# A two-block transformer kernel on eight cores: a norm moved into the next section, scans reordered, weight splits held back, second products three steps behind

## What was changed

- The buffers `x1` and `f2` of the layers are kept for the sections after them, and serve there in place of buffers of the same size.
- In a turn of a layer the second products run three steps behind the first ones, in place of two. The rings of buffers keep their sizes.
- The last norm of tile B (gelu, sum, transposes, statistics, scale, transposes back) leaves the layers' end with its fillers. It stands now in the experts' section, step by step beside tile A's norm. The attended sum of tile B follows it, after the first choice of gates.
- In the gated attention, GpSimd begins to split the routed part's weights only when `kh` is done. ScalarE makes their high parts later. VectorE scans the decay first and its inverse second, each as soon as its own input is there, and multiplies q in after `kh`. The filler ahead of `kh` has 24 transposes in place of 100.
- In the routed part the first two banks of first products are filled expert by expert, both banks with one expert before the next.

```diff
+    m.x1 = ctx.enter_context(nc.sbuf_tensor("x1", [P, 2, KC, T], F32))
+    m.f2 = ctx.enter_context(nc.sbuf_tensor("f2", [P, KC, T], F32))
...
-        x1, f2 = sb("x1", [P, 2, KC, T]), sb("f2", [P, KC, T])
+        x1, f2 = m.x1, m.f2
...
+        BEHIND = 3
...
-            norm_b(LAYERS - 1, len(WINDOW_TILES) - 1)
...
-            gelu_f2(LAYERS - 1, len(WINDOW_TILES) - 1)
-            evac_norm_b(LAYERS - 1, len(WINDOW_TILES) - 1)
...
-                for n in range(FC + 2):
+                for n in range(FC + BEHIND):
                     if n < FC:
                         first_product(n)
-                    if n >= 2:
-                        second_product(n - 2)
+                    if n >= BEHIND:
+                        second_product(n - BEHIND)
...
-            keep_busy(pe, ps, 4, ident, 12)
-            tokens_b(LAYERS - 1, len(WINDOW_TILES) - 1)
-            keep_busy(pe, ps, 4, ident, 28)
-            channels_b(LAYERS - 1, len(WINDOW_TILES) - 1)
-            keep_busy(pe, ps, 4, ident, 14)
...
-            last = len(WINDOW_TILES) - 1
-            sum_b(LAYERS - 1, last)
-            measure_b(LAYERS - 1, last)
-            norm_b(LAYERS - 1, last)
...
+            pool.wait_ge(s["close_var"], 1)
+            deviation(pool, m, m.rstd_b, m.veps_b, T).then_inc(s["close_rs"], 1)
...
+            for c in range(KC):
+                e = act.activation(m.f2[:, c], ps[:, 2 + c, :], ACT.Gelu_apprx_tanh, bias=last_of("b2", c))
+            e.then_inc(s["f2_s"], 1)
             for n in range(SPLIT_FIRST):
                 for k in range(2):
                     high(n, k)
             normal(A)
+            act.wait_ge(s["close_back"], 1)
+            for c in range(KC):
+                e = act.activation(xcur[:, c, HALO:WIN], ps[:, 6 + c, :], ACT.Identity, bias=last_of("ln2_b", c), scale=last_of("ln2_s", c))
+            e.then_inc(s["close_s"], 1)
             logits_out(A)
...
             tokens(A)
-            keep_busy(pe, ps, 0, ident, 22)
+            keep_busy(pe, ps, 0, ident, 8)
+            pe.wait_ge(s["y2_s"], 1)
+            to_tokens(pe, ps, 6, m.f2, T, ident).then_inc(s["close_tr"], 1)
+            keep_busy(pe, ps, 0, ident, 8)
+            pe.wait_ge(s["f2_s"], 1)
             channels(A)
             keep_busy(pe, ps, 0, ident, 15)
+            pe.wait_ge(s["close_nm"], 1)
+            to_channels(pe, ps, 6, close_rows, T, ident).then_inc(s["close_back"], 1)
             pe.wait_ge(s["wg_s"], 1)
             logit_product(A)
...
             dve.wait_ge(m.xt_in, 16)
             attended(A)
-            attended(B)
+            dve.wait_ge(s["f2_s"], 1)
+            dve.tensor_tensor(m.f2[:], m.f2[:], m.x1[:, 1], ALU.add).then_inc(s["y2_s"], 1)
             measure(A)
+            dve.wait_ge(s["close_tr"], 1)
+            statistics(dve, ps, 6, T, s["close_st"], s["close_ag"], s["close_var"], 1, m.stats_b, m.mv_b, m.veps_b, 1e-6)
             normal(A)
+            dve.wait_ge(s["close_rs"], 1)
+            normalise(dve, ps, 6, T, close_rows, m.mv_b, m.rstd_b).then_inc(s["close_nm"], 1)
             normal_rest(A)
             for n in range(SPLIT_FIRST):
                 low(dve, n, 0).then_inc(s["split_first"], 1)
...
                     if c == 0:
                         if n == 0:
                             choice(A)
+                            dve.wait_ge(s["close_s"], 1)
+                            attended(B)
                         if n == 5:
                             normal_rest(B)
...
+            pool.wait_ge(s["kh_s"], 1)
             for p in range(WF_PIECES):
+                if p == WF_FIRST:
+                    pool.wait_ge(s["var2"], 1)
+                    deviation(pool, m, m.rstd_b, m.veps_b, T).then_inc(s["rs2"], 1)
                 pool.wait_ge(s["wf_hi"], p + 1)
                 pool.tensor_tensor(m.wf_low[p], m.wf_raw[p], m.wf_h[:, p * WF_PIECE:(p + 1) * WF_PIECE].bitcast(F32), ALU.subtract).then_inc(s["wf_lo"], 1)
-            pool.wait_ge(s["var2"], 1)
-            deviation(pool, m, m.rstd_b, m.veps_b, T).then_inc(s["rs2"], 1)
...
             high(0)
-            high(1)
             act.wait_ge(s["k_mm"], 1)
             act.activation(f[:], ps[:, 4:6, :], ACT.Sigmoid).then_inc(s["f_s"], 1)
             act.wait_ge(s["f_s"], 1)
...
             for b in range(0, NB, 2):
                 e = act.activation(vt[:, b:b + 2].rearrange("p b d -> p (b d)"), ps[:, 6 + b // 2, :], ACT.Identity)
             e.then_inc(s["v_s"], 1)
+            high(1)
             high(2)
-            high(3)
             act.wait_ge(s["kt_mm"], 1)
             for b in range(0, NB, 2):
                 e = act.activation(ktok[:, b:b + 2].rearrange("p b d -> p (b d)"), ps[:, 6 + b // 2, :], ACT.Identity)
             e.then_inc(s["ktok_s"], 1)
+            high(3)
             high(4)
...
-            keep_busy(pe, ps, 2, ident, 100)
+            keep_busy(pe, ps, 2, ident, 24)
...
+            def scans(k, out, done):
+                dve.tensor_copy(first_steps(starts[:, k]), first_steps(a[:, k])).then_inc(s["first_s"], 1)
+                dve.wait_ge(s["first_s"], k + 1)
+                dve.memset(first_steps(a[:, k]), 0.0).then_inc(s["zero_s"], 1)
+                dve.wait_ge(s["zero_s"], k + 1)
+                for c in range(KC):
+                    e = dve.tensor_tensor_scan(out[:, c], a[:, k, c], starts[:, k, c], 0.0, ALU.mult, ALU.add)
+                e.then_inc(done, 1)
+
+            dve.wait_ge(s["starts_s"], 1)
+            dve.wait_ge(s["a_s"], 1)
+            scans(0, pp, s["pp_s"])
             dve.wait_ge(s["inv_s"], 1)
             dve.tensor_scalar(a[:, 1], a[:, 1], 1.0, None, ALU.add).then_inc(s["plus_s"], 1)
+            dve.tensor_scalar(f[:], f[:], -1.0, 1.0, ALU.mult, ALU.add).then_inc(s["kk_s"], 1)
             dve.wait_ge(s["plus_s"], 1)
-            dve.wait_ge(s["starts_s"], 1)
-
-            dve.tensor_copy(first_steps(starts[:]), first_steps(a[:])).then_inc(s["first_s"], 1)
-            dve.wait_ge(s["first_s"], 1)
-            dve.memset(first_steps(a[:]), 0.0).then_inc(s["zero_s"], 1)
-
-            dve.wait_ge(s["a_s"], 1)
-            dve.tensor_scalar(f[:], f[:], -1.0, 1.0, ALU.mult, ALU.add).then_inc(s["kk_s"], 1)
-            dve.wait_ge(s["sq_s"], 1)
-            dve.tensor_tensor(qt[:], ps[:, 0:2, :], sq[:], ALU.mult).then_inc(s["q_s"], 1)
-            dve.wait_ge(s["zero_s"], 1)
-            for c in range(KC):
-                e = dve.tensor_tensor_scan(rp[:, c], a[:, 1, c], starts[:, 1, c], 0.0, ALU.mult, ALU.add)
-            e.then_inc(s["rp_s"], 1)
-            for c in range(KC):
-                e = dve.tensor_tensor_scan(pp[:, c], a[:, 0, c], starts[:, 0, c], 0.0, ALU.mult, ALU.add)
-            e.then_inc(s["pp_s"], 1)
+            scans(1, rp, s["rp_s"])
             dve.wait_ge(s["rp_s"], 1)
             dve.wait_ge(s["kk_s"], 1)
             dve.tensor_tensor(kt[:], f[:], rp, ALU.mult).then_inc(s["kt_s"], 1)
...
                 end = split(pp)[:, c, :, CH - 1:CH].to_broadcast([P, CHUNKS, CH])
                 e = dve.tensor_tensor(split(kh[:])[:, c], split(kt[:])[:, c], end, ALU.mult)
             e.then_inc(s["kh_s"], 1)
+            dve.wait_ge(s["sq_s"], 1)
+            dve.tensor_tensor(qt[:], ps[:, 0:2, :], sq[:], ALU.mult).then_inc(s["q_s"], 1)
...
-            def first_product(n):
+            def of_expert(n, e):
+                products(pe, ps[:, n % R_BANK, :], [(weight(w_h, W_TOP, e * KC + k, H1, n), weight_low(W_TOP, e * KC + k, H1, n), xm_h[:, e, k], xm_l[:, e, k])
+                                                    for k in range(KC)], start=e == 0, stop=False)
+
+            def of_bias(n):
                 bank = ps[:, n % R_BANK, :]
-
-                wait(pe, s["h_s"], n + 1 - R_BANK)
-                for e in range(E1):
-                    if n == 0:
-                        pe.wait_ge(s["xm_s"], e + 1)
-                    products(pe, bank, [(weight(w_h, W_TOP, e * KC + k, H1, n), weight_low(W_TOP, e * KC + k, H1, n), xm_h[:, e, k], xm_l[:, e, k])
-                                        for k in range(KC)], start=e == 0, stop=False)
                 pe.matmul(bank, b1_h[:, n * P:(n + 1) * P], ohT[:], start=False, stop=False)
                 pe.matmul(bank, b1_l[:, n * P:(n + 1) * P], ohT[:], start=False, stop=True).then_inc(s["w1_mm"], 1)
+
+            def first_product(n):
+
+                pe.wait_ge(s["h_s"], n + 1 - R_BANK)
+                for e in range(E1):
+                    of_expert(n, e)
+                of_bias(n)
...
-            for n in range(IC + 2):
+
+            for e in range(E1):
+                pe.wait_ge(s["xm_s"], e + 1)
+                for n in range(R_BANK):
+                    of_expert(n, e)
+            for n in range(R_BANK):
+                of_bias(n)
+            for n in range(R_BANK, IC + R_BANK):
                 if n < IC:
                     first_product(n)
-                if n >= 2:
-                    second_product(n - 2)
```

(35 more changed lines are left out.)

## The computation

```python
# x: (1, 4096, 256); mod values sa, ca, ga, sb, cb, gb come from a small product, once per block
h = _layernorm(x) * (1 + ca) + sa
for i in range(4):                                  # "layers"
    q, k, v = h @ Wq[i] + bq[i], h @ Wk[i] + bk[i], h @ Wv[i] + bv[i]
    Q, K = elu(q) + 1, elu(k) + 1
    V = Q * sum(K * v) / (Q * sum(K) + 1e-6)        # sums over all 4096 tokens
    h = _ln(gelu(gelu(V @ Wo[i] + bo[i])) + h, ln1)
    f = gelu(gelu(h @ W1[i] + b1[i]) @ W2[i] + b2[i])
    h = _ln(f + h, ln2)                             # of the last layer: the moved norm
x = x + ga * h
h = _layernorm(x) * (1 + cb) + sb
x = x + gb * top2_of_8_experts(h)                   # "experts", hidden 512
h = _layernorm(x) * (1 + ca2) + sa2
q = silu(h @ Wq.T); f = sigmoid(h @ Wk.T); v = h @ Wv.T
S_t = sigmoid(f_t)[:, None] * S_(t-1) + (1 - f_t)[:, None] * v_t[None, :]
x = x + ga2 * (_rmsnorm(q_t @ S_t) @ Wo.T)          # "gated attention", two heads of 128
h = _layernorm(x) * (1 + cb2) + sb2
y = gelu(h @ W1[e] + b1[e]) @ Wo + bo + h           # "routed part": e is the best of 4
x = x + gb2 * _ln(y)
```

## The kernel as it stood

| | |
|---|---|
| median of 3 runs | 1585.85 us (1584.67 to 1586.27) |
| the profiled execution | 1585.19 us, span of the slowest core 1583.5 us |
| spans of the cores | 1576.6 to 1583.5 us |
| granted TensorE clock, cores | 0.955 to 0.970 |
| busy, share of the span | PE 89%, DVE 60%, ACT 57%, POOL 44% |
| layers end, experts' section starts | PE's last filler ends near 1216.1 us, the next section's first instructions start at 1217.2 |
| from there to the first expert product | 12.8 us |
| gated attention's section | 1409.0 to about 1478 us |
| in the routed part, mask of the last expert | PE idle 0.49 us before it |
| one first or second product in a turn | about 1.4 us of PE |

### Profiler output for the unedited kernel

How to read it: one execution, slowest core, us unless ns; L and a number is a source line. 1 busy time by engine, 2 the same in 40 slices (tenths; PEclk the granted TensorE clock), 3 DMA queues, 4 the chain that set the end, 5 groups by cost and what they waited for, 6 DMA issues and landing times. The chain is left out here.

```text
span 1583.5 us, 23589 instructions; the slowest of 8 cores (1576.6 to 1583.5 us)
## 1 busy us (share of the span) xinstructions
PE 1417.1 (89%) x7301; PEld 1181.0 (75%) x7301; DVE 953.8 (60%) x1758; ACT 909.1 (57%) x1485; POOL 698.8 (44%) x527
## 2 busy tenths in 40 slices
PE   5997899998987999998979999999888899987697
PEld 5776777777776777787767777777776898776575
DVE  5467787753666777745676787636642566746411
ACT  2686665665875656656865655657553676543211
POOL 2443456455424455545424555455343574325111
PEclk8799999999999999999989999999999999998899
DMA  6120000000110000000100000000300433030000
GB/s 208 49 63 3 1 1 1 1 1 1 48 34 1 1 1 1 1 0 14 51 17 1 1 1 1 1 1 25 106 30 0 141 107 107 28 120 17 1 1 14
DMA packets 15809, 47.58 MB, mean 30 GB/s; under 512 B 1204, under 2 KB 6716, under 8 KB 12872
## 3 DMA queue, kind: packets, MB, share of 16 engines
q1 hardware_dynamic: 15688, 46.07, 9.3%
HBM read 45.52 MB, written 0.55 MB: 29 GB/s over the span
## 5 line engine op out<-in xcount | busy, mean ns | idle before, releaser
L590 POOL TENSOR_TENSOR h_l<-hf,h_h 128x512 fp32r<-128x512 f32 (+2 forms) x232 | 277.5, 1204 | 223.0 <-ACT h_h L746 222.6
L121 PE MATMUL ps<-x_h,whi 128*128 128x512 f32 (+2 forms) x824 | 311.3, 382 | 18.3 <-ACT h_h L746 7.1
L743 ACT ACTIVATE hf<-ps,prm 128x512 f32<-128x512 f32 (+2 forms) x232 | 149.0, 642 | 303.9 <-PE ps L126 221.4
L122 PE MATMUL ps<-x_h,wlo 128*128 128x512 f32 (+2 forms) x824 | 302.0, 371 | 0.0
L126 PE MATMUL ps<-x_l,whi 128*128 128x512 f32 (+2 forms) x824 | 242.4, 376 | 27.6 <-DVE x_l L1046 21.8
L126 PEld LDWEIGHTS ps<-x_l,whi 128*128 128x128 f32 x824 | 149.2, 193 | 64.4 <-issue 39.4
L121 PEld LDWEIGHTS ps<-x_h,whi 128*128 128x128 f32 x824 | 159.0, 193 | 47.5 <-issue 22.1
L122 PEld LDWEIGHTS ps<-x_h,wlo 128*128 128x128 f32 x824 | 159.2, 193 | 23.8
L885 PE MATMUL ps<-h_h,whi 128*128 128x512 f32 (+2 forms) x464 | 171.1, 373 | 0.0
L886 PE MATMUL ps<-h_h,wlo 128*128 128x512 f32 (+2 forms) x464 | 170.1, 371 | 0.0
L1020 DVE RECIPROCAL V<-V 128x512 f32<-128x512 f32 (+2 forms) x50 | 146.1, 2921 | 5.2
(11 more groups left out here) (326 smaller groups left out, 2963.2 us busy)
## 6 DMA issues: line engine op xcount, KB each, us to landing
xcur<-in_wmoe SPq DMA_DIRECT2D x9, 1024.0 KB, 5.4
stage_b<-in_wl SPq DMA_DIRECT2D x16, 320.0 KB, 3.0
wide<-in_wmoe SPq DMA_DIRECT2D x5, 1024.0 KB, 5.5
xt<-in_x SPq DMA_DIRECT2D x8, 512.0 KB, 8.8
stage_b<-in_wl SPq DMA_DIRECT2D x16, 256.0 KB, 2.7
xcur<-in_wf SPq DMA_DIRECT2D x4, 1024.0 KB, 11.1
wide<-in_wmod SPq DMA_DIRECT2D x2, 1536.0 KB, 14.6
stage_a<-in_wl SPq DMA_DIRECT2D x4, 768.0 KB, 5.3
```

The lines of the kernel that those rows point to most:

```text
L121: pe.matmul(out, wh, mh, start=start and i == 0, stop=False)
L122: pe.matmul(out, wl, mh, start=False, stop=False)
L590: pool.tensor_tensor(h_l[:, n % R_HH, 0:w], hf[:, n % R_HF, 0:w], h_h[:, n % R_HH, 0:w].bitcast(F32), ALU.subtract).then_inc(s["h_l_s"], 1)
L743: act.activation(hf[:, n % R_HF, 0:w], ps[:, n % R_BANK, 0:w], ACT.Gelu_apprx_tanh, bias=vec(L, "b1", n))
```

## Measured

The edit saved 2.6% of the run time.

The kernel after takes 1545.84 us in the median of four runs, the one before 1586.06 us. The ratio is 0.974, with a 95% interval of 0.972 to 0.976: about 40 us faster. The profiled execution took 1546.84 us.

A forecast was written before the change was run, and what follows sets the result against it. The prediction took TensorE as the limit over most of the span; end of the layers 11, gated attention 12, main loop 4 and routed part nothing summed to 27 us, from 1585.85 to 1559 us, range 1550 to 1568.

The forecast's parts named there:

- the main loop: Second products of the layers: one more step of slack removes most of TensorE's 6.4 us of waits for GpSimd's remainders; about 4 us.
- The gated attention: From the first scan's input to the transposes: holding GpSimd back and both scan pairs at 2.3 us gain about 12 us.
- The first half of the step: Gated attention: scans take 10.32 and 2.31 us because GpSimd splits weights; held back, both pairs take 2.3, ending 13.4 us earlier.
- the step that the splits would then run under TensorE's products: Gated attention: the later splits, some 4.6 us each, run under TensorE's products; only the product with q takes back 1 us.
- The closing norm: Between layers and experts: tile B's last norm moved into tile A's section, which starts 13.9 us earlier; gain about 11 us.
- The terms that the prediction lists: Tile A's 12.8 us chain: VectorE's sum 1.2, statistics 2.0, rows 1.9 for B added, B's attended sum 1.9 removed; about 2.5 net.
- The routed part: First products there: interleaving two banks hides only a 0.49 us wait and delays the first activation; no gain.
- The one way to a slower kernel that the prediction named: Main loop: third first product waits 1.4 us for its bank in some 29 turns; 41 us against 23 saved, 1604 us; chance 0.02.

## Looking back

### Why the prediction was wrong

The measured time is 1545.84 us; forecast were 1559 us, with 1550 to 1568 as the range. The direction was right, and the size of two terms was not: one was 24 us too small, one 9.5 us too large, so the total came nearer than its worst term only because the two errors partly offset each other.

**The main cause: the main loop brought 28 us, not 4.** With the second products three steps behind as the only edit, the kernel took 1559.24 us against 1586.79, and with them put back to two steps in the changed kernel, the median core needed 28.1 us more. The prediction priced this part by one list entry, TensorE's 6.4 us of waits for h_l, the remainders of the hidden activations that GpSimd makes inside the turn, and added a little for x_l, the remainders of the next tile's input. That was the step that failed. The waits that mattered stand at the seam between two turns. There ScalarE has, behind the eighth hidden part of a tile, the high part and the full copy of the next tile's input, the evacuation of a norm, v_h (the high part of the attended value) and the second gelu, and VectorE and GpSimd follow it. With three steps, one more second product of 1.4 us stands between the eighth hidden part and the next turn: 4.69 us in place of 3.29, while ScalarE needs 4.55 us to reach v_h in both kernels. The waits for v_h went from 22 times to 7, and those for its remainder v_l from 7.0 to 3.1 us. From start to start, the third to seventh turn of a layer took 29.3 to 28.8 us in place of 30.9 to 29.9, and the last half tile, from its first product to its last second product, 16.5 us in place of 19.2. The second turn went the other way, from 30.7 to 33.1 us: its attention product stands at a step with one second product less ahead of it, and its wait for v_h grew from 1.35 to 2.56 us. With three steps only late in the turn, the layers kept 21 of the 28 us, though h_l's waits rose to 7.2 us; with three steps only early they lost 5 us, though h_l's waits fell to 3.7.

**Why even the whole list of waits was too small.** In one layer's stretch of 341.3 us TensorE's idle time fell by 4.2 us, yet the stretch by 10.2. The other 6.0 us had been recorded as busy. A matmul of 512 columns is recorded with 0.39 us while the next can start 0.23 us behind it, so each wait shows 0.16 us too short; and a matmul at 1.2 GHz is longer. By the spacing of the starts, an estimate is 6 to 8 us of waits and 3 to 4 of slow clock. The slow clock counted where it fell. In the layer's last half tile TensorE held 6.8 us at 1.2 GHz before, behind a wait of 2.36 us, and none after; with three steps as the only edit, such a tile took 16.5 us without slow clock and 18.0 with 3.4 us of it. Earlier in this stretch it did not: with two steps put back, four cores held 10.2 us at 1.2 GHz and took 341.4 to 341.6 us, four held 17.1 and took 341.2 to 341.3. The prediction read only the entry it was looking for, and took idle for all there was to gain. What lets the clock fall in one tile and not in another was not tried.

**The gated attention brought 2.5 us, not 12.** The first half of the step was right: the scans were slow because GpSimd was splitting weights. Both pairs took 2.34 us after, and the transposes came 13.7 us sooner after the decay's sigmoid. What failed is the step that the splits would then run under TensorE's products, for 1 us of q's product and nothing else. They ran beside VectorE's later work as well. The product of q with the decay took 4.58 us in place of 1.22, and the remainders of the normed output up to 5.07 in place of 0.69. With the splits moved off these two operations they took 1.23 and 0.69 us, the section fell from 66.6 to 62.7 us, and 3.36 us turned up on a tiny addition instead, in place of 0.17.

From the transposes behind the scans to the section's last product the median core needed 24.6 us before and 35.3 after, which takes back most of the 13.7 us. The two slowed operations are 7.7 us of it. Some 3 us are left, and some 3 also with the splits moved off them, where the same way took 31.0 us. The slow clock may be these: on that way TensorE held 4.1 us at 1.2 GHz before, 17.1 after and 13.7 with the splits moved. On core 7 the 32 products of the chunk states took 3.04 us in place of 2.16. TensorE's last idle time ahead of them was 4.75 us; with the splits moved it was 1.40 us, and they took 2.95. Neither the clock nor the shorter filler ahead of `kh` was tried by itself.

What separates the slowed operations from the others is where their operands lie. VectorE's operations that read PSUM kept their times beside the splits (the masked product, 128x1024, took 1.23 us beside a split; q's first product, of the same size, 1.22 with no split running). The slowed ones have all their operands in SBUF, and end at or up to 1.1 us behind the end of a split (the addition at 1419.81 us, the split at 1419.79). GpSimd waited too: the split that followed the first, while q's product still ran, took 5.51 us in place of 4.53. The Trainium skill, SBUF — State Buffer, section "SBUF: two separate sides", states it as a rule: VectorE with two SBUF inputs or in a two-port mode and GpSimd share a pair of ports as an exclusive lock, held for a whole instruction. The trace agrees for the operations with two SBUF inputs, in both directions. The addition on 128x4 values has one SBUF input; its 3.36 us fit the rule if it ran in a two-port mode, which the trace does not show. The prediction used the effect for the scans and did not ask what else would fall under the splits once they were moved.

**The closing norm brought 9.8 us in its stretch, 8.7 in the kernel, for 11 forecast.** On core 7 the section started 1.7 us behind the last product of the layers in place of 15.7, as forecast. But its chain to the first expert product grew from 12.8 to 17.1 us, by 4.3 and not by 2.5. The terms that the prediction lists (1.2, 2.0 and 1.9, less 1.9) already make 3.2. Beyond them, only VectorE's work for B was counted, while B's statistics now stand ahead of A's scaling, and TensorE transposes B's rows back ahead of A's product with the gate weights. The experts gave back 1 to 2 us.

**The routed part: nothing was forecast, and nothing came** (105.3 and 105.2 us). From its first to its last product the interleaving saved 0.8 us, 64.0 to 63.1.

**The one way to a slower kernel that the prediction named** (the third first product of every turn waiting 1.4 us for its bank) did not come: the wait for h_h in the layers fell from 7.1 to 4.5 us.

### What to carry to other kernels

Where a loop of turns keeps TensorE busy, look at the seam: list what ScalarE still has to do behind the last hidden part, and compare its length with the work TensorE has left. One product of 1.4 us more there brought 1.0 to 1.6 us in most turns here, and cost 2.3 in one. Take the gain from start-to-start distances at such a place, not from the idle column, and note where the granted clock is low.

When GpSimd work with large SBUF operands is moved, list every VectorE operation with only SBUF operands, tiny ones too, in the place that it moves to, and price each as waiting for the GpSimd instruction to end.

### What was not expected of the hardware

- A VectorE addition on 128x4 values that takes 0.17 us alone took 3.36 us beside a GpSimd subtraction of 128x2048, and ended as that ended. What such an operation pays is the rest of the GpSimd instruction, not a share of its own length.
- Of 10.2 us gained in a layer's stretch, 6.0 had been recorded as busy time of TensorE, with the same number of matmuls.
- Fewer short waits went with more of the full clock: on core 7, the layers' middle stretch held 17.1 us at 1.2 GHz before and 10.2 after, and with three steps as the only edit 6.8. What it cost depended on the place. In a layer's last half tile 3.4 us of it made the tile 1.5 us longer (16.5 to 18.0), while with two steps the stretch took 341.4 to 341.6 us with 10.2 us of it and 341.2 to 341.3 with 17.1.
